# Output projection over four partial outputs, between ratio attention and the layers

### What is the reference?

```python
h = layernorm(x) * (1 + ca) + sa
x = x + ga * ratio_attention(h)        # ends in: out @ w_out + b_out
h = layernorm(x) * (1 + cb) + sb       # the part that the change touches runs from out to here
x = x + gb * ffn(h)                    # two layers of window attention and gated MLP
```

### What was edited?

The four partial outputs are no longer added: for each half of the output features, eight matmuls (four partial outputs, two halves of input features) accumulate in one PSUM tile, with the same `w_out`. The bias times the gate is computed once, ScalarE adds it to xT in place, and VectorE multiplies the PSUM tile by the gate and adds it to xT in one instruction per half. The two halves are added on GpSimd ahead of the mean and of the variance, so that each is one matmul instead of two. ScalarE does the last scale and shift in place of VectorE, and writes 1/deviation to PSUM. ps_y and cen have two buffers. The loops over chunks are written out, and the order is one of turns: in turn n TensorE projects one half of chunk n+2, takes the mean of chunk n+1, projects the other half, and takes the variance of chunk n; ScalarE adds the bias to chunk n+1, squares it, and finishes chunk n.

```diff
         w = sb("w_out", [P, DH, D])
         og = sb("og", [P, 2, GROUPS, DH, CH])
-        o01 = sb("o01", [P, DH, CH])
-        o23 = sb("o23", [P, DH, CH])
-        oT = sb("oT", [P, DH, CH])
-        gated = sb("gated", [P, DH, CH])
+        hsum = sb("hsum2", [P, CH])
+        cen = sb("cen2", [P, 2, DH, CH])
+        sq = sb("sq2", [P, DH, CH])
+        sqsum = sb("sqsum2", [P, CH])
+        lnv = sb("lnv2", [P, CH])
         normed = sb("normed2", [P, DH, CH])
-        xs = sb("xs2", [P, DH, CH])
-        cen = sb("cen2", [P, DH, CH])
-        sq = sb("sq2", [P, DH, CH])
-        lnv = sb("lnv2", [P, CH])
-        rstd = sb("rstd2", [P, CH])
-        ps_y = t.enter_context(nc.psum_tensor("ps_y", [P, DH, CH], F32))
+        bias = sb("bias2", [P, DH])
+        ps_y = t.enter_context(nc.psum_tensor("ps_y", [P, 2, DH, CH], F32))
         ps_s = t.enter_context(nc.psum_tensor("ps_s2", [P, 2, CH], F32))
+        ps_r = t.enter_context(nc.psum_tensor("ps_r2", [P, CH], F32))
         block = t.enter_context(nc.Block())
+
+        def turns(turn, lowest, highest):
+            for n in range(-highest, NC - lowest):
+                turn(lambda off: n + off if 0 <= n + off < NC else None)
+
+        def chunk(i):
+            return slice(i * CH, (i + 1) * CH)
 
         @block.sync
         def _(sp):
+            def load(i):
+                if i >= 2:
+                    sp.wait_ge(s["y_done"], (i - 1) * DH + ONE)
+                for g in range(GROUPS):
+                    sp.dma_start(og[:, i % 2, g], groups_in[g, :, chunk(i)].rearrange("(h p) n -> p h n", p=P))\
+                      .then_inc(s[f"o_loaded{i % 2}"], 16)
+
+            load(0)
             sp.dma_start(w[:], a["L0_attn_w_out"].rearrange("(h p) n -> p h n", p=P)).then_inc(s["w_loaded"], 16)
-            with sp.Fori(0, NC // 2) as i2:
-                for b in range(2):
-                    i = i2 * 2 + b
-                    sp.wait_ge(s["o_ready"], i2 * 2 + ONE)
-                    for g in range(GROUPS):
-                        sp.dma_start(og[:, b, g], groups_in[g, :, ds(i * CH, CH)].rearrange("(h p) n -> p h n", p=P))\
-                          .then_inc(s[f"o_loaded{b}"], 16)
+            for i in range(1, NC):
+                load(i)
             weights.load_window(sp, 0)
             weights.wait_window(sp)
 
-
-
-        def chunks(eng, turn):
-            with eng.Fori(0, NC // 2 - 1) as i2:
-                for b in range(2):
-                    turn(i2 * 2 + b, i2 * 2 + (b + 1), (i2 * 2 + (b + 2), b, i2 + 1))
-            turn(NC - 2, NC - 1, None)
-            turn(NC - 1, None, None)
-
...
-            def sum_pair(i, b, i2):
-                pool.wait_ge(s[f"o_loaded{b}"], i2 * (16 * GROUPS) + 16 * GROUPS + ONE)
-                pool.wait_ge(s["o_ready"], i + ONE)
-                nc.gpsimd.tensor_tensor(o23[:], og[:, b, 2], og[:, b, 3], ALU.add).then_inc(s["pair_b"], 1)
-
-            def turn(i, nxt, ahead):
-                if ahead:
-                    sum_pair(*ahead)
-
-            nc.gpsimd.memset(f0[:, :, 0:1], 0.0).then_inc(s["zeroed"], 1)
-            nc.gpsimd.memset(f0[:, :, 1 + N:], 0.0).then_inc(s["zeroed"], 1)
-            sum_pair(0, 0, 0)
-            sum_pair(1, 1, 0)
-            chunks(pool, turn)
+            def sum_halves(i):
+                if i is not None:
+                    pool.wait_ge(s["x_ready"], i * DH + DH + ONE)
+                    if i:
+                        pool.wait_ge(s["mean_done"], i + ONE)
+                    nc.gpsimd.tensor_tensor(hsum[:], xT[:, 0, chunk(i)], xT[:, 1, chunk(i)], ALU.add).then_inc(s["hsum_ready"], 1)
+
+            def sum_squares(i):
+                if i is not None:
+                    pool.wait_ge(s["sq_ready"], i + 1 + ONE)
+                    if i:
+                        pool.wait_ge(s["var_done"], i + ONE)
+                    nc.gpsimd.tensor_tensor(sqsum[:], sq[:, 0, :], sq[:, 1, :], ALU.add).then_inc(s["sqsum_ready"], 1)
+
+            def turn(at):
+                sum_halves(at(1))
+                sum_squares(at(0))
+
+            nc.gpsimd.memset(f0[:, :, 0:1], 0.0)
+            nc.gpsimd.memset(f0[:, :, 1 + N:], 0.0)
+            turns(turn, 0, 1)
 
...
-            def project(i):
-                pe.wait_ge(s["o_ready"], i + 1 + ONE)
-                pe.wait_ge(s["gate_done"], i * DH + ONE)
-                for m in range(DH):
-                    for k in range(DH):
-                        mm = nc.tensor.matmul(ps_y[:, m, :], w[:, k, m * P:(m + 1) * P], oT[:, k, :],
-                                              start=(k == 0), stop=(k == DH - 1))
-                mm.then_inc(s["y_done"], 1)
+            def project(i, m):
+                if i is not None:
+                    if m == 0:
+                        pe.wait_ge(s[f"o_loaded{i % 2}"], (i // 2 + 1) * 16 * GROUPS + ONE)
+                        if i >= 2:
+                            pe.wait_ge(s["x_ready"], (i - 1) * DH + ONE)
+                    for g in range(GROUPS):
+                        for k in range(DH):
+                            mm = nc.tensor.matmul(ps_y[:, i % 2, m, :], w[:, k, m * P:(m + 1) * P], og[:, i % 2, g, k, :],
+                                                  start=(g == 0 and k == 0), stop=(g == GROUPS - 1 and k == DH - 1))
+                    mm.then_inc(s["y_done"], 1)
 
             def mean(i):
-                pe.wait_ge(s["x_ready"], i + 1 + ONE)
-                pe.wait_ge(s["cen_ready"], i + ONE)
-                for m in range(DH):
-                    mm = nc.tensor.matmul(ps_s[:, 0, :], c.mean_w[:], xs[:, m, :], start=(m == 0), stop=(m == DH - 1))
-                mm.then_inc(s["mean_done"], 1)
-
-            def turn(i, nxt, ahead):
-                if nxt is not None:
-                    project(nxt)
-
-                pe.wait_ge(s["sq_ready"], i + 1 + ONE)
-                pe.wait_ge(s["ln_done"], i + ONE)
-                for m in range(DH):
-                    mm = nc.tensor.matmul(ps_s[:, 1, :], c.mean_w[:], sq[:, m, :], start=(m == 0), stop=(m == DH - 1))
-                mm.then_inc(s["var_done"], 1)
-                if nxt is not None:
-                    mean(nxt)
+                if i is not None:
+                    pe.wait_ge(s["hsum_ready"], i + 1 + ONE)
+                    if i:
+                        pe.wait_ge(s["cen_ready"], i + ONE)
+                    nc.tensor.matmul(ps_s[:, 0, :], c.mean_w[:], hsum[:], start=True, stop=True).then_inc(s["mean_done"], 1)
+
+            def variance(i):
+                if i is not None:
+                    pe.wait_ge(s["sqsum_ready"], i + 1 + ONE)
+                    if i:
+                        pe.wait_ge(s["ln_done"], i + ONE)
+                    nc.tensor.matmul(ps_s[:, 1, :], c.mean_w[:], sqsum[:], start=True, stop=True).then_inc(s["var_done"], 1)
+
+            def turn(at):
+                project(at(2), 0)
+                mean(at(1))
+                project(at(2), 1)
+                variance(at(0))
 
             pe.wait_ge(s["w_loaded"], 16 + ONE)
-            project(0)
-            mean(0)
-            chunks(pe, turn)
+            turns(turn, 0, 2)
 
...
         @block.scalar
         def _(act):
+            def add_bias(i):
+                if i is not None:
+                    for m in range(DH):
+                        nc.scalar.activation(xT[:, m, chunk(i)], xT[:, m, chunk(i)], ACT.Identity, bias=bias[:, m:m + 1])\
+                          .then_inc(s["x_biased"], 1)
+
+            def square(i):
+                if i is not None:
+                    act.wait_ge(s["cen_ready"], i + 1 + ONE)
+                    if i:
+                        act.wait_ge(s["sqsum_ready"], i + ONE)
+                    nc.scalar.activation(sq[:], cen[:, i % 2], ACT.Square).then_inc(s["sq_ready"], 1)
+
+            def deviation(i):
+                if i is not None:
+                    act.wait_ge(s["var_done"], i + 1 + ONE)
+                    nc.scalar.activation(lnv[:], ps_s[:, 1, :], ACT.Ln, bias=c.eps[:, 0:1]).then_inc(s["ln_done"], 1)
+                    act.wait_ge(s["ln_done"], i + 1 + ONE)
+                    if i:
+                        act.wait_ge(s["norm_done"], i + ONE)
+                    nc.scalar.activation(ps_r[:], lnv[:], ACT.Exp, scale=-0.5).then_inc(s["rstd_ready"], 1)
+
+            def modulate(i):
+                if i is not None:
+                    act.wait_ge(s["norm_done"], i + 1 + ONE)
+                    for m in range(DH):
+                        nc.scalar.activation(f0[:, m, 1 + i * CH:1 + (i + 1) * CH], normed[:, m, :], ACT.Identity,
+                                             scale=c.mod[:, 4, m:m + 1], bias=c.mod[:, 3, m:m + 1]).then_inc(s["out_ready"], 1)
+
+            def turn(at):
+                add_bias(at(1))
+                square(at(1))
+                deviation(at(0))
+                modulate(at(0))
+
             act.preload_act_table_set("natural_log_exp_and_others")
-            with act.Fori(0, NC) as i:
-
```

(82 more changed lines are left out.)

### Where does the old version spend its time?

The page is one execution under the profiler, slowest core; times in us unless marked ns, Lnnn a source line. Parts: engine busy times, 40 slices in busy tenths (PEclk is TensorE's granted clock), DMA queues, the critical chain, the costliest instruction groups (busy, mean ns, idle before and its releaser), DMA issues. The chain is left out here.

```text
span 4724.5 us, 146715 instructions
## 1 busy us (share of the span) xinstructions
PE 4495.7 (95%) x49556; PEld 2199.5 (47%) x49556; DVE 3808.3 (81%) x5640; ACT 3420.4 (72%) x4607; POOL 3109.0 (66%) x2078
## 2 busy tenths in 40 slices
PE   8899999999999999999999997699998989999899
PEld 5344444444444444444444442277774436777543
DVE  6799999999999999999999997566663336666433
ACT  6799999999999999999999995255553225555322
POOL 5899999999999999999999995222221012222110
PEclk9899999999999999999999998899999999999999
DMA  5400100100000011011000002300000000000000
GB/s 174 154 18 26 30 25 19 30 28 16 30 28 19 26 29 27 17 30 29 15 30 28 22 24 85 108 4 4 4 3 19 0 24 4 4 4 4 0 14 22
DMA packets 136783, 139.10 MB, mean 29 GB/s; under 512 B 43353, under 2 KB 103937, under 8 KB 136705
## 3 DMA queue, kind: packets, MB, share of 16 engines
q1 hardware_dynamic: 136704, 138.27, 9.6%
HBM read 92.05 MB, written 46.14 MB: 29 GB/s over the span
## 5 line engine op out<-in xcount | busy, mean ns | idle before, releaser
L763 POOL TENSOR_TENSOR y<-y 128x1024 f32<-128x1024 f32 x1408 | 2618.7, 1893 | 65.4 <-ACT y L858 65.0
L894 DVE TENSOR_TENSOR wt<-ps_n,y 128x512 f32<-128x512 f32 x4096 | 2608.0, 686 | 37.3 <-PE ps_n L781 17.7
L858 ACT ACTIVATE y<-ps_d 128x1024 f32<-128x1024 f32 x2048 | 1990.2, 1032 | 178.9 <-PE ps_d L781 100.4
L781 PE MATMUL ps_n<-qr,kr 96*32 96x512 bf16 x16384 | 1424.5, 380 | 0.0
L781 PE MATMUL ps_d<-qf,kf 96*32 96x512 bf16 x16416 | 1245.3, 379 | 13.4 <-PEq L136 13.4
L801 PE MATMUL ps_o<-wt,v_pair 128*32 128x512 f32 x8200 | 1065.1, 595 | 7.0 <-DVE wt L894 0.5
L781 PEld LDWEIGHTS ps_n<-qr,kr 96*32 96x32 bf16 x16384 | 433.2, 95 | 817.5 <-DVE wt L894 591.8
L781 PEld LDWEIGHTS ps_d<-qf,kf 96*32 96x32 bf16 x16416 | 436.4, 96 | 602.8 <-issue 257.5
L866 ACT ACTIVATE y<-y 128x1024 f32<-128x1024 f32 x640 | 681.4, 1065 | 0.0
L1380 ACT ACTIVATE wa_pr<-wa_sm,wa_mn 128x256 f32<-128x256 f32 x512 | 254.2, 497 | 324.6 <-DVE wa_mn L1463 324.6
L1207 POOL TENSOR_TENSOR wa_u<-wa_u,wa_vs 128x256 f32<-128x256 f32 x64 | 46.8, 731 | 660.9 <-DVE wa_vs L1431 660.9
(11 more groups left out here) (160 smaller groups left out, 3958.2 us busy)
## 6 DMA issues: line engine op xcount, KB each, us to landing
qk_parts<-p SPq DMA_DIRECT2D x48, 512.0 KB, 3.9
value_groups<-osb SPq DMA_DIRECT2D x512, 32.0 KB, 1.6
og<-value_groups SPq DMA_DIRECT2D x32, 512.0 KB, 7.1
kf<-qk_parts SPq DMA_DIRECT2D x64, 96.0 KB
kr<-qk_parts SPq DMA_DIRECT2D x64, 96.0 KB
qf<-qk_parts SPq DMA_DIRECT2D x128, 48.0 KB
qr<-qk_parts SPq DMA_DIRECT2D x128, 48.0 KB
xn<-in_L_attn_x SPq DMA_DIRECT2D x8, 512.0 KB, 5.1
```

Of the source, the lines that this page charges most:

```text
L763: nc.gpsimd.tensor_tensor(y[:, r], y[:, r], y[:, r], ALU.mult).then_inc(sq_pool, 1)
L781: mm = nc.tensor.matmul(out[COLS * g:COLS * (g + 1)], stationary[:, at + COLS * g:at + COLS * (g + 1)], moving, start=True, stop=True)
L858: nc.scalar.activation(y[:, u % YRING], ps_d[:, u % 2], ACT.Abs_reciprocal_sqrt).then_inc(rsqrt_done, 1)
L894: nc.vector.tensor_tensor(wt[:, tile % WRING, :], ps_n[:, tile % NRING, :], y[:, u % YRING, tile % 2, :], ALU.mult).then_inc(w_ready, 1)
```

### How long did it take before?

| what | us |
|---|---|
| median of 3 runs | 4727.31 (4722.9 to 4728.77) |
| profiled execution, its own time | 4726.38 |
| its span in the trace | 4724.5 |
| PE busy, whole span | 4495.7 (95%) |
| DVE busy, whole span | 3808.3 (81%) |
| `close_attention`: first DMA issue to the first memset of the stage behind | 2897.15 to 3028.63 |

### What was expected?

TensorE was to be the bound: last projection by 3030, 7 us of stalls and a tail of about 20 us, so the stage ends at 3058, 29 us later. Forecast 4756 us, range 4744 to 4770.

### Faster or slower?

Slower: a run takes 0.57% more time than it did.

The changed kernel takes 4754.62 us (median of 5 runs, 4751.61 to 4755.82), against 4728.77 (5 runs) before: 1.0057 times as long, 95% interval 1.0042 to 1.0072. The medians differ by 25.9 us.

The account below looks back on a forecast made before the run.

Parts of the forecast that it names:

- TensorE would become the bound: Projections in the changed stage: one instruction every 0.43 us at full clock, 32 a chunk instead of 8, 13.8 us.
- half clock would cost 2.1 us at the start: First projections of the stage: eight take 5.78 us at half clock against 3.69, about 2.1 us more.
- a loop through the previous variance: Ahead of each mean: about 8.2 us of steps against 6.9 of half projection, 1.4 us stall in five turns, 7 us.
- a tail of about 20 us: Behind the last projection: the loop unhidden, then mean, centring, square and the last two chunks' finishing steps, about 20 us.
- the stage would end 29 us later: End of the changed stage: its last instruction at 3058 instead of 3028.3, making the kernel slower by about 29 us.
- The prediction's own terms, 3030, 7 and 20: Stage end: last projection issued by 3030, 7 us of stalls ahead of means, about 20 us behind the last projection.
- the layers behind might gain from a higher clock: Layers after the stage: continuous matmuls might keep their clock higher and give back the 29 us, about 4725 us; faster 0.02.
- The two low slices: Clock of 0.8 to 0.9 in the first slices of the layers behind, read as room for a higher clock.
- the shorter norm: Norm matmuls on TensorE: mean and variance shrink to four instructions in all for a chunk, 1.7 us.

### Why was the prediction right, and where its terms were off?

The main cause of the loss is the added TensorE work. The kernel before projected the sum of the four partial outputs, 8 instructions a chunk; the changed one projects each of the four, 32 a chunk. Made alone in the kernel before, this contraction took `close_attention`, the stage that was changed, from 131.5 to 170.9 us and the kernel from 4727.79 to 4766.4. With the sums kept and everything else changed, the stage took 121.8 us and the kernel 4713.76. With the whole change the stage takes 162.1 us: the loss of 39.4 and the gain of 9.7 make up its 30.6 to within 0.9.

**That TensorE would become the bound, with an instruction every 0.43 us.** Right. Sixteen projection instructions take 6.86 us in the changed kernel. TensorE waited much of the stage before, but removing a wait pays only up to what takes its place: in the contraction made alone, idle time fell by 30.9 us and busy time rose by 71.5. The price of a float32 projection is that of two instructions of 0.43 us for 512 columns, which at the full 2.4 GHz is 4.0 cycles a column (0.86 x 2400 / 512). The Trainium skill, page "FP8 and Floating Point Precision", section "TensorE Precision Notes", says that true float32 takes four passes through the array; the trace agrees in the time. At 0.86 us a matmul, a sum that VectorE and GpSimd make once ahead of it is cheap beside three more contractions in float32.

**That half clock would cost 2.1 us at the start.** The mechanism was right and the size a little low. The first 48 projection instructions took 23.3 us instead of 20.6 at 0.43 each: 2.7 us. With the bias added one turn earlier the same cost was 1.6 us, and with the contraction made alone 1.8, so the miss is within what this cost varies by from trace to trace. The granted clock was 0.50 in the stretch in which TensorE began, 0.93 in the next 10 us, and 1.00 from 2915 to 3035, where before the change it was 0.77 to 0.88 from 2935 to 3015. That full clock is what the added matmuls gave back: made alone in the kernel before they brought it to 1.00 from 2922 to 3042, while with the sums kept and everything else changed it stayed at 0.67 to 0.81. The mean of a projection instruction fell from 839 to 604 ns. The Trainium skill, page "TensorE: Matmul & The Clock Gate", section "What's actually happening", says that the default state is throttled and that activity releases the throttle; the trace agrees, with 0.53 again in the stretch from 3035 on, where TensorE does little.

**That a loop through the previous variance would stall each of five means by 1.4 us.** Right: 1.36 us, five times (8.2 less the 6.9 that hides it is 1.3, where the prediction wrote 1.4). The loop's length of 8.2 us was right as a sum, but not in every term: scale and shift and the next bias on ScalarE, put at four times 0.63 (2.5 us), took 1.52 and 1.32 (2.84); exponential, residual and hand-overs were each a little shorter. With the bias added one turn earlier, the idle time ahead of the means vanished, the stage took 149.6 us and the kernel 4746.35. So the order on ScalarE is a second cause and not the main one: it is worth 11.0 us of the stage, 8.1 in the five turns and 2.9 behind the last projection.

**That a tail of about 20 us would follow the last projection.** 21.7 us, from 3032.13 to 3053.83. Two terms make up the difference. The variance that opens the tail, 0.86 us, was already among the six that the prediction set ahead of the last projection; only five stand there. And the mean in the tail runs at half clock: the centring begins 2.11 us after it (3041.38 to 3043.49), 1.17 in a turn (2956.00 to 2957.17). The two variances behind it run at half clock too (1.92 and 2.08 us for two instructions, 1.02 in the turns), but both end while ScalarE is still busy with its square or its scaling (3045.17 against 3045.81, 3049.28 against 3049.82), so they cost nothing.

**That the stage would end 29 us later and the kernel take 4756 us.** The stage became 30.6 us longer, the kernel took 4754.62. (The prediction's own terms, 3030, 7 and 20, add up to 3057, where it wrote 3058.) The forecast added its 29 us for the stage to the earlier median of 4727.31; the medians of five runs each differ by 25.9, from 4728.77. That 4756 lies within 1.4 us of the measured time is in part luck: the forecast growth was 3.1 us too large, and the time that it was added to 1.5 too low. The profiled runs differ by 25.3, since in the changed kernel's trace the stage began 5.1 us sooner. Its starts lie between 2892.02 and 2897.15 in five traces of kernels that are alike up to there; 3.9 of the 5.1 us are already there at the first matmul of the ratio attention with the values (199.2 before, 195.3 after). Why is open, and the stage's length is the safer measure of the change.

**That the layers behind might gain from a higher clock and give it all back.** They did not: 1695.9 us before, 1695.8 after, with the same granted clock in each of five stretches. The two low slices of the page that suggested it run from 2834.7 to 3070.9, and only their last 42 us belong to the layers. The time of the layers can move with their clock, though, if not that way: they took 1701.8 us with the contraction made alone and 1702.1 with the bias added earlier, where the clock of two stretches was lower.

What the prediction did not say is that the rest of the change, without the contraction, is a gain of 9.7 us for the stage. It netted the shorter norm and the new order against the matmuls in one sum, so the gain stayed hidden in it.

### What carries over to other kernels?

Before moving additions into a matmul's contraction, multiply the added instructions by their spacing at full clock and set that against the idle time it can remove: here 192 times 0.43, 82 us, against 44 us of waits for the sums, of which 13 at the start are the load's and stay. That leaves a loss of 51 us, which was enough to tell the direction. The contraction alone lost 39.4, mainly as the projections also ran at a higher clock: together they took 113.0 us instead of 43.3, 69.7 more and not 82. When a change has several parts, cost each alone; one of them may carry a gain that another eats. In an order of turns, look on the engine with the most small steps for work that depends on nothing recent (here a bias) behind work that does, since all that comes after it waits too.

### What did the runs show of the hardware beside that?

VectorE and GpSimd took turns in the kernel before when all operands of both were in SBUF. From its timeline, a scale and shift, a normalization twice, and a centring, each with the GpSimd addition of partial outputs beside it, and one undisturbed scale and shift:

```profile
2930.55 3.03 DVE L1040 TENSOR_SCALAR f<-normed,mod 128x512 f32 x2 [0.17 <-DVE normed L1037]
2930.90 2.40 POOL L949 TENSOR_TENSOR o<-og 128x1024 f32<-128x1024 f32 x1 [16.92 <-DMA og<-value_groups]
...
2958.06 2.35 POOL L949 TENSOR_TENSOR o<-og 128x1024 f32<-128x1024 f32 x1 [19.50 <-DMA og<-value_groups]
2958.09 3.40 DVE L1037 TENSOR_TENSOR normed<-cen,rstd 128x1024 f32<-128x1024 f32 x1 [0.28 <-ACT rstd L1009]
2961.66 1.00 DVE L1040 TENSOR_SCALAR f<-normed,mod 128x512 f32 x2 [0.17 <-DVE normed L1037]
...
2988.03 1.23 DVE L1037 TENSOR_TENSOR normed<-cen,rstd 128x1024 f32<-128x1024 f32 x1 [0.28 <-ACT rstd L1009]
2988.09 3.36 POOL L949 TENSOR_TENSOR o<-og 128x1024 f32<-128x1024 f32 x1 [20.54 <-DMA og<-value_groups]
...
2994.56 1.22 DVE L1033 TENSOR_TENSOR cen<-xs,ps_s 128x1024 f32<-128x1024 f32 x1
2994.72 2.36 POOL L949 TENSOR_TENSOR o<-og 128x1024 f32<-128x1024 f32 x1 [3.27 <-DVE oT L1020]
```

Whichever began second took longer by about the time that the first still had to run: the normalization 3.40 us instead of 1.23 at 2958, the addition 3.36 instead of 2.35 at 2988, the pair of scale and shift 3.03 instead of 1.00. The centring, which reads the mean from PSUM, ran beside an addition with neither longer. The changed kernel puts one operand of each VectorE instruction of the stage in PSUM; what that alone is worth was not tried. The undisturbed pair on VectorE (1.00 us) is also faster than the pair on ScalarE that replaced it (1.52 us), which stands in the loop.
